# Self edges packed out of the lists of a graph kernel, and added from rows loaded directly

**Profile.** How to read it: one execution, slowest core, us unless ns; L and a number is a source line. 1 busy time by engine, 2 the same in 40 slices (tenths; PEclk the granted TensorE clock), 3 DMA queues, 4 the chain that set the end, 5 groups by cost and what they waited for, 6 DMA issues and landing times.

```text
span 6657.0 us, 95493 instructions
## 1 busy us (share of the span) xinstructions
PE 4517.6 (68%) x19868; PEld 2660.6 (40%) x19868; DVE 2896.0 (44%) x8807; ACT 1380.7 (21%) x3792; POOL 4814.1 (72%) x5031
## 2 busy tenths in 40 slices
PE   7577777777777766777777777775666666666666
PEld 5344444444444454444444444443333333333333
DVE  4555555555555573333333333334444444444444
ACT  1233333333333331111111111111111111111111
POOL 0677777777777657777777777776777777777776
PEclk9788888888888857888788888887777777777777
DMA  5344444444444363333333333333444444444443
GB/s 166 94 109 108 109 108 109 108 108 109 109 108 108 101 191 111 111 111 111 111 111 111 111 111 111 111 112 93 117 118 117 117 117 117 117 117 117 117 117 98
DMA packets 391361, 758.43 MB, mean 114 GB/s; under 512 B 137655, under 2 KB 231672, under 8 KB 391318
## 3 DMA queue, kind: packets, MB, share of 16 engines
q0 software_dynamic: 239136, 659.92, 35.4%
q10 hardware_dynamic: 70462, 52.75, 2.6%
q1 hardware_dynamic: 81720, 45.29, 2.5%
HBM read 704.52 MB, written 53.05 MB: 114 GB/s over the span
## 4 chain that ended last, share of the span: by engine, by line
PE 30%; POOL 28%; issue 21%; DMA 10%; DVE 7%; DVEq 2%; ACT 1%; ACTq 1%; POOLq 0%; SPq 0%
POOL work L556 28%; PE wide L900 24%; DMA work<-table,idx 9%; DVE hots L1405 2%; PE wide L1033 2%; DVEq L1184 1%; PE wide L912 1%; DMA table_dst<-work 1%; PE wide L874 1%; PE wide L935 1%; DVE sums L1460 1%; DVE turned_top L1241 0%; DVE score L1231 0%; DVE leaky L1233 0%; DMA table<-work 0%
## 5 line engine op out<-in xcount | busy, mean ns | idle before, releaser
L556 POOL DMA_INDIRECT work<-table,idx x4983 | 4722.6, 948 | 1588.0 <-issue 1463.2
L900 PE MATMUL wide<-work,hots 128*64 128x256 f32 (+1 forms) x9966 | 3200.0, 484 | 1181.7 <-DMA work<-table,idx 747.4
L900 PEld LDWEIGHTS wide<-work,hots 128*64 128x64 f32 x9966 | 1650.6, 175 | 2409.8 <-issue 1683.0
L1418 DVE TENSOR_TENSOR sums<-sums,wide 128x128 f32 x832 | 240.2, 289 | 1908.9 <-PE wide L912 1742.1
L643 ACT ACTIVATE group_sums<-wide 64x256 f32<-64x256 f32 (+1 forms) x1248 | 471.3, 378 | 2553.0 <-PE wide L900 2553.0
L1405 DVE TENSOR_SCALAR hots<-wide,rel_cols,heads 128x64 f32<-128x64 f32 x3322 | 862.2, 336 | 99.9 <-DVE sums L1418 96.1
L912 PE MATMUL wide<-ident,group_sums 64*128 64x64 f32 x2496 | 409.9, 245 | 197.7 <-ACT group_sums L643 175.1
L1254 DVE TENSOR_TENSOR work<-work,wide 128x1024 f32<-128x1024 f32 x416 | 481.4, 1213 | 2.2 <-ACT wide L671 2.2
L912 PEld LDWEIGHTS wide<-ident,group_sums 64*128 64x128 f32 x2496 | 247.4, 138 | 529.0 <-issue 501.6
L620 ACT ACTIVATE idx<-idx_cols 128x12 int32 (+1 forms) x420 | 86.6, 207 | 1335.9 <-DMA work<-table,idx 1309.2
L1033 PE MATMUL wide<-heads 128*91 128x256 f32 x1104 | 307.7, 403 | 8.7 <-DVE heads L1425 8.6
(11 more groups left out here) (134 smaller groups left out, 2752.5 us busy)
## 6 DMA issues: line engine op xcount, KB each, us to landing
work<-table,idx POOLq DMA_INDIRECT x4983
table<-work ACTq DMA_DIRECT2D x48, 264.0 KB, 2.3
heads<-table SPq DMA_DIRECT2D x137, 91.0 KB
table<-heads ACTq DMA_DIRECT2D x137, 91.0 KB
out<-heads ACTq DMA_DIRECT2D x137, 91.0 KB
work<-in_x SPq DMA_DIRECT2D x48, 256.0 KB, 2.7
work<-in_x SPq DMA_DIRECT2D x20, 512.0 KB, 4.7
table<-work ACTq DMA_DIRECT2D x20, 512.0 KB, 4.8
```

The lines of the kernel that those rows point to most:

```text
L556: pool.indirect_dma_start(gathered(blk.slot, widths[r])[0:blk.rows, c, :], None, tables[r], bass.IndirectOffsetOnAxis(ap=idx[blk.slot][0:b ...
L900: mm = pe.matmul(banks[2 + half][0:WINDOW, 0:widths[r]], hot[blk.slot][0:rows, c * WINDOW:(c + 1) * WINDOW], gathered(blk.slot, widths[r]) ...
L1418: dve.tensor_tensor(win, win, new, ALU.add).then_inc(R[r]["added"], 1)
```

**Starting point.**

| what | before |
|---|---|
| time, median of 3 (lowest to highest) | 6658.97 us (6653.31 to 6663.26) |
| time of the profiled execution, its span | 6658.94 us, 6657.0 us |
| PE, DVE, ACT, POOL busy | 68%, 44%, 21%, 72% |
| gathers (L556), in all three rounds | 4983, 948 ns each; idle before them 1588.0 us, of which 1463.2 us "issue" |
| sums of chunks (L900), matrix passes on PE | 9966, 484 ns each |
| scaling of 128x1024 on DVE (L1254) | 1213 ns each |
| mean DMA rate | 114 GB/s |

**Task.**

```python
loop = arange(12500)
src = concatenate([s, d, loop]); dst = concatenate([d, s, loop])
order = argsort(dst, stable=True); src = src[order]; dst = dst[order]

# round 0: attention, 8 heads of 32
h = x @ W                                     # per head
e = leaky_relu(a_src.h[src] + a_dst.h[dst], 0.2)
p = exp(e - max(e))
out = segment_sum(p * h[src], dst) / segment_sum(p, dst)
x = layernorm(x + out + x)
# rounds 1 and 2: weighted sums
agg1 = segment_sum(w * x[src], dst);  h1 = agg1 @ W1 + b1
z = leaky(concat(h1, root1)) @ W2
agg2 = segment_sum(w * z[src], dst) + b2
x = layernorm(x + leaky(concat(leaky(agg2), root2) @ Wl + bl))
```

**Modification.** The self edges leave the lists. VectorE loads the edge lists as 128 runs of 1,821 edges, marks the last self edge of each node, and moves the others up in seven steps with predicated copies. Eight indirect DMAs write the packed runs to flat lists in HBM, which are loaded again and turned into columns as before. A flag and a weight stand beside each kept edge, from which each window's column of self weights comes out in round 0. There are now 200,000 kept edges: 1,563 chunks, 391 groups in each round. In each round SyncE loads the 64 table rows of each group's window directly, and TensorE adds one more product to each group (64 rows by a diagonal matrix that ScalarE makes). In round 0 VectorE scales these rows, and ScalarE makes their exponentials; the self scores come from the first stage. In the first stage the copy of the rows goes to ScalarE, the splitting to POOL, the stores to SyncE, with three and four buffers where there were two.

```diff
-    CHUNKS = -(-E // P)
+    KEPT = E - N
+    CHUNKS = -(-KEPT // P)
+    RUN = -(-E // P)
+    RW = RUN + 160
+    MOVED = RW - 2
+    PLACE_BITS = 7
...
+            def load_selves(r):
+
+                def step(blk):
+                    at_least(sp, R[r]["group_done"], (blk.b - 1) * BLOCK_GROUPS)
+                    sp.sem_inc(waited, 1)
+                    for q in range(len(blk.sizes)):
+                        sp.dma_start(self_rows(blk.slot, widths[r])[:, q, 0:D],
+                                     tables[r][bass.ds(window_base(blk, q), WINDOW), 0:D]).then_inc(self_rows_in[blk.slot], 16)
+                return step
...
+            def scatter_runs(half):
...
+                for flat, run in ((flat_d, run_d), (flat_s, run_s), (flat_w, run_w), (flat_fv, run_fv)):
+                    pool.indirect_dma_start(flat, bass.IndirectOffsetOnAxis(ap=run_off[half][:, 0:1], axis=0),
+                                            run[at, 0:RUN], None).then_inc(scattered, 16)
...
+            def scale_hot_self(blk, factor):
+
+                for q in range(len(blk.sizes)):
+                    last = act.activation(hot_self[blk.slot][:, q * WINDOW:(q + 1) * WINDOW], ident[HALF:P, HALF:P], ACT.Copy,
+                                          scale=factor[:, bass.ds(blk.group + q, 1)])
+                return last
...
                 for c in range(q * GROUP, q * GROUP + blk.sizes[q]):
                     mm = pe.matmul(banks[2 + half][0:WINDOW, 0:widths[r]], hot[blk.slot][0:rows, c * WINDOW:(c + 1) * WINDOW],
-                                   gathered(blk.slot, widths[r])[0:rows, c, :], start=(c == q * GROUP),
-                                   stop=(c == q * GROUP + blk.sizes[q] - 1))
+                                   gathered(blk.slot, widths[r])[0:rows, c, :], start=(c == q * GROUP), stop=False)
+                if r == 0 and q == 0:
+                    pe.wait_ge(self_scaled, blk.b + 1)
+                    pe.sem_inc(waited, 1)
+                mm = pe.matmul(banks[2 + half][0:WINDOW, 0:widths[r]], hot_self[blk.slot][:, q * WINDOW:(q + 1) * WINDOW],
+                               self_rows(blk.slot, widths[r])[:, q, :], start=False, stop=True)
                 mm.then_inc(R[r]["group_done"], 1)
...
+            for b in range(PLACE_BITS):
+                by = 1 << b
+                dve.wait_ge(packing, 2 * b + 6)
+                dve.tensor_scalar(moves[:, 0:MOVED], packed[:, 0:MOVED], 1 << (SRC_BITS + b), None, ALU.bitwise_and).then_inc(packing, 1)
+                dve.wait_ge(packing, 2 * b + 7)
+                for run in (run_w, run_fv, packed):
+                    last = dve.copy_predicated(run[:, 0:MOVED - by], moves[:, by:MOVED], run[:, by:MOVED])
+                last.then_inc(packing, 1)
...
                         dve.tensor_tensor(v, v, pr.unsqueeze(3).broadcast_to((rows, size, H, HD)), ALU.mult).then_inc(scaled, 1)
+                        if q == 0:
+                            scale_selves(blk)
...
+            def scale_selves(blk):
...
+                dve.tensor_tensor(v, v, pr.unsqueeze(3).broadcast_to((WINDOW, g, H, HD)), ALU.mult).then_inc(self_scaled, 1)
```

More of the change, by code:

```diff
@@ L60, in build @@
     AW = PARTS * H
-    CHUNKS = -(-E // P)
-    LAST_EDGES = E - (CHUNKS - 1) * P
+    GW = TW + 1
+    AX = AW + 2 * H
+    KEPT = E - N
+    CHUNKS = -(-KEPT // P)
+    LAST_EDGES = KEPT - (CHUNKS - 1) * P
+    PCHUNKS = -(-E // P)
+    PLAST = E - (PCHUNKS - 1) * P
+    RUN = -(-E // P)
+    RW = RUN + 160
+    MOVED = RW - 2
+    PLACE_BITS = 7
+    SRC_BITS = 14
+    HALF = P // 2
+    FLAT = P * RUN
+    assert N < 1 << SRC_BITS and (P - 2) * RUN + RW <= E and RW < 2 * RUN and HALF == WINDOW
     GROUPS = -(-CHUNKS // GROUP)
@@ L66, in build @@
     FULL_TILES, LAST_NODES = N // P, N % P
-    assert D == 2 * P and CHUNKS % GROUP == 1 and LAST_EDGES < P and FULL_TILES % 2 == 1 and LAST_NODES
+    assert D == 2 * P and LAST_EDGES < P and LAST_EDGES % 32 == 0 and FULL_TILES % 2 == 1 and LAST_NODES
     TURNS = (CHUNKS - 1) // BLOCK // 2
[L71 to L81, removed]
+    WHOLE = TURNS * 2 * BLOCK
+    TAIL = [Block(TURNS * 2, 0, TURNS, WHOLE // GROUP, WHOLE, (CHUNKS - WHOLE,), P)]
+    assert 0 < CHUNKS - WHOLE <= GROUP and TAIL[0].group % 2 == 0 and GROUPS == TAIL[0].group + 1
     def full_block(turn, slot):
@@ L110, in over_blocks_ahead @@
         step(end[-1], None, None)
[L112 to L149, removed]
     def over_chunks(eng, step):
-        with eng.Fori(0, CHUNKS - 1) as c:
+        with eng.Fori(0, PCHUNKS - 1) as c:
             step(c, P)
-        step(CHUNKS - 1, LAST_EDGES)
-    BATCH = -(-N // (2 * TURNS))
+        step(PCHUNKS - 1, PLAST)
+    BATCH = N // (2 * TURNS)
     LAST_BATCH = N - (2 * TURNS - 1) * BATCH
-    assert 0 < LAST_BATCH <= BATCH <= P and LAG % 2 == 0
+    assert 0 < BATCH <= LAST_BATCH <= P and LAG % 2 == 0
     def node_batch(turn, slot):
@@ L195, in build, with first_stored @@
     T0, T1 = 2, 4
-    ROWS1 = 5
+    X0, ROWS0, ROWS1 = 4, 3, 5
+    SPLIT = 9
+    SCATTER_AT, RELOAD_AT = 34, 42
+    FIRST = [Batch(b, b % 2, b // 2, b * T0 * P, T0, P) for b in range(FULL_TILES // T0)]
+    for t in range(FULL_TILES // T0 * T0, FULL_TILES + 1):
+        b = len(FIRST)
+        FIRST.append(Batch(b, b % 2, b // 2, t * P, 1, P if t < FULL_TILES else LAST_NODES))
+    def first_stored(sems, eng):
+        for s in range(ROWS0):
+            eng.wait_ge(sems[s], 32 * len(range(s, len(FIRST), ROWS0)))
     FINISH = [Batch(b, b % ROWS1, b // ROWS1, b * T1 * P, T1, P) for b in range(FULL_TILES // T1)]
@@ L240, in build @@
         base_i = sb("base_i", [1, GROUPS], I32)
-        span = sb("span", [P, 5])
+        span = sb("span", [P, 12])
+        worst = sb("worst", [P, 2])
+        first_f = sb("first_f", [P, 1])
+        run_base = sb("run_base", [P, 1])
+        run_at = sb("run_at", [P, 1])
+        run_off = [sb(f"run_off{h}", [HALF, 1], I32) for h in (0, 1)]
+        row_no = sb("row_no", [P, 1])
+        self_max = sb("self_max", [1, 1])
+        fv_in = [sb(f"fv_in{s}", [P, BLOCK]) for s in (0, 1)]
         peak = sb("peak", [P, H])
@@ L278, in build @@
         prob_p = [banks[4 + s][:, 288:288 + BLOCK * H] for s in (0, 1)]
+        self_prob_p = [banks[s][HALF:P, 0:BLOCK_GROUPS * H] for s in (0, 1)]
         def turned16(half):
@@ L297, in build @@
         take = carve(sums)
-        src_rows, dst_rows = take(CPAD).bitcast(I32), take(CPAD).bitcast(I32)
-        w_rows = take(CPAD)
-        src_f, dst_f, w_stage = take(CPAD), take(CPAD), take(CPAD)
+        run_d, run_s = take(RW).bitcast(I32), take(RW).bitcast(I32)
+        run_w, run_fv = take(RW), take(RW)
+        step_up, gone = take(RW), take(RW)
+        packed, moves = take(RW).bitcast(I32), take(RW).bitcast(I32)
+        moves_f, packed_f = moves.bitcast(F32), packed.bitcast(F32)
+        RUNS_END = 8 * RW
+        src_f, dst_f = take(CPAD), take(CPAD)
+        src_rows, dst_rows = src_f.bitcast(I32), dst_f.bitcast(I32)
+        w_rows, fv_rows = take(CPAD), take(CPAD)
+        a_all, a_prod = src_f[:, 0:2 * D], dst_f[:, 0:KB * D]
         base_raw = take(GROUPS).bitcast(I32)
@@ L335, in build, with self_rows, self_scores @@
         x1_in = [take(D).rearrange("p (t f) -> p t f", t=1) for s in (0, 1)]
+        assert take(0).shape[1] == 0
+        take = carve(heads[HALF:P, N - 4096:N])
+        selves = [take(BLOCK_GROUPS * GW) for s in (0, 1)]
+        hot_self = [take(BLOCK_GROUPS * WINDOW) for s in (0, 1)]
+        self_mask, self_w = take(GROUPS), take(GROUPS)
+        assert x1_in[1].shape[1] == 1 and 3 * D * KB + CPAD < N - 4096
+        def self_rows(slot, width):
+            return selves[slot][:, 0:BLOCK_GROUPS * width].rearrange("p (q f) -> p q f", q=BLOCK_GROUPS)
+        def self_scores(slot, n):
+            return adst_rec[slot][:, :].rearrange("p (q a) -> p q a", q=BLOCK_GROUPS)[:, 0:n, AW // 2:AX // 2]
         rcp_c = [small[s][:, 8:8 + T1 * H] for s in range(ROWS1)]
@@ L348, in build @@
         rows_in, rows_zero = sem("rows_in"), sem("rows_zero")
+        run_in, packing, scattered = sem("run_in"), sem("packing"), sem("scattered")
         base_ok, base_mm, base_done = sem("base_ok"), sem("base_mm"), sem("base_done")
@@ L370, in build @@
             R[r]["rows"] = [sem(f"r{r}_rows{s}") for s in (0, 1)]
+            R[r]["self_hot"] = sem(f"r{r}_self_hot") if r else None
+        self_rows_in = [sem(f"self_rows_in{s}") for s in (0, 1)]
         adst_in = [sem(f"adst_in{s}") for s in (0, 1)]
@@ L379, in build @@
         span_chain = sem("span_chain")
[L381 to L382 removed]
+        plain_free, plain_ids_in, plain_chain, plain_peaked, plain_scored, plain_weighed = (
+            sem("plain_" + n) for n in ("free", "ids_in", "chain", "peaked", "scored", "weighed"))
+        plain_rows = [sem(f"plain_rows{i}") for i in range(4)]
         plain_scaled, plain_turned, plain_added = sem("plain_scaled"), sem("plain_turned"), sem("plain_added")
@@ L425, in _ @@
         def _(sp):
```

(175 more changed lines are left out.)

283 lines of the change are left out of this document (164 added, 119 removed).

**Forecast.** The prediction took POOL's gathers, one each 1.25 us, to set the pace in all three rounds. Gains of 245 + 55 + 15 = 315 us gave 6,345 us, range 6,250 to 6,440 us.

**Outcome.** Run time went down by 3.8%.

The changed kernel takes 6408.74 us (median of 4, 6404.2 to 6410.01) where the kernel before took 6657.83 us (6653.31 to 6663.26): a ratio of 0.9624, 95% interval 0.9608 to 0.9641, or 249 us less.

A forecast was written before the change was run, and what follows sets the result against it.

The forecast's parts named there:

- Rounds 1 and 2, 245 us of gain: Gathers of rounds 1 and 2: 98 fewer in each save 122 us a round, 245 us, with the added product hidden.
- Round 0, 55 us of gain taken between nothing and 122: Round 0: 98 fewer gathers save up to 122 us, but the self product lengthens a block's loop; 55 us taken.
- The hope that a busier TensorE would get a higher clock: Round 0: TensorE idles less, so its clock may rise and the sum shorten; part of the 55 us taken.
- The first stage, 15 us of gain: Stage before round 0: packing adds an estimated 70 us, but beside node batches with more buffers; 15 us of gain taken.
- The strongest rival: Scatter to one-word rows goes out word by word, adding 8,300 us, ending near 14,700 us; slower in all given 0.05.

**Why the prediction was near, and where it missed.**

The prediction gave 6,345 us; the measured time is 6408.74 us, 64 us later. The sum had three terms.

*Rounds 1 and 2, 245 us of gain.* This held: they lost 121.6 and 121.1 us. **The main cause of the measured 249 us is that each round issues 98 fewer gathers, and POOL's gathers, one each 1.25 us, set the pace of rounds 1 and 2 and nearly that of round 0**: POOL issued 1361 of them in 1700 us of round 1, as many as before the change (1360), though TensorE had become busy 81% instead of 71%. With one more gather in twelve left out of rounds 1 and 2, 260 in all, while TensorE multiplied old rows in their place, the changed kernel fell from 6408.74 to 6091.91 us, 1.22 us for each. The added product of every group was hidden, as foreseen: TensorE was busy 85% of round 1 in that run without a change of POOL's pace. The DMA engines were busy only 43% of round 1 in the changed kernel and 44% in that run.

*Round 0, 55 us of gain taken between nothing and 122.* The path was right and the loss on it set too high. It had been read that the sum of a block's third group (its last four chunks) ends only 0.15 us before the gather that it frees, and that the self product would lengthen this loop by up to 0.92 us a block. In the stretch shown it took 1.15 us at the granted clock 0.50, TensorE's lower level of 1.2 GHz, and the gather came 0.8 us late; one block earlier it took 0.66 us at 1.00 (2.4 GHz), and the gather came 0.2 us late. So not every block lost the product: after 56 of the 121 late sums it took about 1.1 us, after the others mostly 0.66, and a gather went from 1.253 to 1.280 us on average, 0.33 us a block of twelve. The hope that a busier TensorE would get a higher clock and shorten the late sum failed: the mean clock in round 0 was 0.84 before and after, and the late sum shown took 3.8 us at a clock near 0.5, the one before the change 3.68 us at 0.54. Round 0 and the stage behind it gave 85.6 us, 37 short of the full 122. With the third group's self product left out, and everything else kept, the kernel took 6366.07 us and a gather 1.255 us again: this one product is what the 37 us were lost to.

*The first stage, 15 us of gain.* This step failed: that the packing would be hidden beside the node batches, which the deeper buffers were to keep running. The stage became 72.6 us longer, 87.6 us worse than the term. Two causes were shown, one behind the other. While VectorE packs, POOL's small splitting operations (16 elements a row, several for each node batch) last as long as whole passes of VectorE: 2.1 us instead of 0.2. With the predicated copies in pieces of 228 columns one of these operations fell to 0.5 us. And the stores, which wait for the splitting, had been put into SyncE's queue in front of the loads of later nodes: TensorE waited 97 us for these. With the stores back on ScalarE alone that wait fell to 2 us, though TensorE then waited 62 us for ScalarE, whose stores stand before its next copies and wait for the splitting, and the kernel took 6371.55 us; with the short pieces alone it took 6389.03 us; with both, 6338.85 us, and the first round began at 217.54 us, where the kernel before had begun it at 215.22 and the changed one at 287.81.

So the splitting beside whole passes and the stores in the queue of the loads made the stage longer: with both put right, the packing, although its copies in pieces took 60 us of VectorE instead of 44, fits beside the node batches, whose last product on TensorE then ends at 190.5 us, in the changed kernel at 261.4 and before the change at 201.4. Even so the expected gain of 15 us is missed by 17: the first gather comes 27.0 us after that last product, where before the change it came 13.8 after it. TensorE turns the packed lists into columns only behind the last batch, from 194.6 to 203.8 us, where before the change it did this ahead of the batches, from 19.4 to 29.4 us. In the changed kernel this is 12.6 of the 72.6 us, and the later end of the batches 60.0. An earlier scatter and turning was not tried.

The three terms differ from the measured ones by +87.6, -30.6 and +2.3 us, and the end by +5.0, together 64.3: the misses of two terms partly cancel, so that the total lies this near is in part luck.

Behind the finding on POOL and VectorE stands the Trainium skill, page "SBUF — State Buffer", section "Who interferes with whom": VectorE and GpSimd share a pair of SBUF ports as an exclusive lock for a whole instruction; a `tensor_tensor` with both inputs in SBUF contends with GpSimd's reads, and a `tensor_reduce` on trn2 does not. The trace agrees: a splitting operation took 1.85 us beside a tensor_tensor of 1.90 us, and 0.26 us beside a tensor_reduce of 1.87 us.

The strongest rival, that a scatter to lists of one word a row goes out word by word and adds 8,300 us, fell: the eight scatters took 0.9 to 1.1 us of POOL each, moved their 3.40 MB (850,432 words) in no more than 640 packets and landed after 4.7 to 7.9 us (medians of each list's two).

**What to carry to other kernels.**

Where one engine's issue rate sets the pace, count its instructions: in the rounds, work moved to engines with slack was free here, except at the one place where it lengthened the wait for a buffer. Before moving small steps to another engine in order to overlap them with a long pass, ask whether the two engines can run at the same time on the same memory, and cut the long pass into pieces if they can't. A queue that holds loads shouldn't hold stores that wait for a late step: the loads behind them become late too, and four load buffers instead of two did not prevent it here.

**What the runs showed of the hardware that was not expected.**

- A POOL operation of 16 elements a row lasted as long as the VectorE pass that it met when that was a predicated copy (2.0 to 2.2 us), a tensor_tensor from SBUF (1.85 to 1.86) or a tensor_scalar of 1,661 columns (0.98), but 0.2 to 0.3 us beside a tensor_reduce of 1.87 us.
- An indirect scatter from 64 partitions of 1,661 words each, to a list with rows of one word, cost POOL 0.9 to 1.1 us to issue, as much as a gather of 128 rows, and eight of them went out in at most 640 packets.
- In rounds 1 and 2 the gathers kept 1.25 us while the core's DMA rate rose from 111 and 117 to 125 and 131 GB/s.
- In round 0 the same eight matrix passes took 1.98 us at the granted clock 1.00 and 3.80 us at 0.52, the latter after TensorE had waited for the running maximum; the two passes of a self product took 0.66 and 1.15 us at 1.00 and 0.50.
